# Self attention scores from two-part operands in one 64-row tile, with the value products of two key tiles issued together

### What does this kernel compute?

```python
def holo_linear(x, basis, phase, amp):
    resonance = jnp.einsum('bli,hi->blh', x, basis)
    w = amp * jnp.cos(phase)
    return jnp.einsum('blh,oh->blo', resonance, w)
...
q = split_heads(holo_linear(x, basis_q, phase_q, amp_q))
k = split_heads(holo_linear(x, basis_k, phase_k, amp_k))
v = split_heads(holo_linear(x, basis_v, phase_v, amp_v))
attn = jnp.einsum('bhqd,bhkd->bhqk', q, k) * scale
attn = jax.nn.softmax(attn, axis=-1)
out = jnp.einsum('bhqk,bhkd->bhqd', attn, v)
out = out.transpose(0, 2, 1, 3).reshape(Bsz, Ls, C)
return holo_linear(out, basis_o, phase_o, amp_o)
...
x = _layernorm(x + _L0_attn_ref(x, ...), axis=-1)
```

### What does the change do?

Queries and keys are kept as two parts each, high and low, 4-byte words of which the high part is rounded to the type fp32r that TensorE reads. The projection makes the two parts with two ScalarE reads and one VectorE subtraction, and stores each by one DMA. The stacks are float32 and hold 48 product rows (high and low, and one of them again) and two rows for the maximum, all in one 64-row tile. So one matmul makes a half of the scores where two accumulated before; the maxima's matmul is in fp32r too and has 48 rows. The ones are filled into 32 rows of each half of the key stack, and the loads of the first heads wait for that. Scores and maxima of a tile are issued S0, M1, M0, S1. The value products are issued two tiles at a time, behind the scores of the tiles 2, 4 and 6 and of tile 0 of the next slot. The transpose of the maxima is in fp32.

```diff
@@ -217,22 +217,22 @@
...
         full = sb("split_full", [P, NB, CH], F32)
-        parts = sb("split_parts", [P, NB, 3, CH], BF16)
+        halves = sb("split_halves", [P, NB, 2, CH], F32R)
         tmp = sb("cos_tmp", [96, 2, D], F32)
         ps = psum("ps_split", [P, NB, CH], F32)
         ps_res = psum("ps_res", [P, 2, CH], F32)
...
         stored = [sem(f"stored{r}") for r in range(NB)]
         v_made, v_read = sem("v_made"), sem("v_read")
         jobs = []
         for c in range(CHUNKS):
-            for which, dram, scale, order in ((0, G.q_dram, DH ** -0.5, (1, 0, 2)), (1, G.k_dram, 1.0, (2, 0, 1, 0))):
+            for which, dram, scale, order in ((0, G.q_dram, DH ** -0.5, (0, 1)), (1, G.k_dram, 1.0, (1, 0))):
                 for blk in range(2):
                     r = slice(HARM * which, HARM * which + HARM)
                     jobs.append(Job([(G.holo[r, 0, 0, blk * P:(blk + 1) * P], resT[r, c * CH:(c + 1) * CH])], CH, scale,
-                                    None, [(0, CH, view, t) for t, view in head_views(dram, order, c, blk)]))
+                                    None, head_views(dram, c, blk, order)))
         block = st.enter_context(nc.Block())
 
         @block.tensor
...
@@ -279,7 +283,10 @@
             link(dve.tensor_tensor(G.holo[0:HARM, 0, 1, :], G.holo[0:HARM, 0, 1, :], G.holo[0:HARM, 1, 1, :], ALU.mult))
             dve.tensor_tensor(G.holo[0:96, 0, 0, :], G.holo[0:96, 0, 0, :], G.holo[0:96, 1, 0, :],
                               ALU.mult).then_inc(w_made, 1)
-            split_rest(dve, jobs, full, parts, read, rest, split)
+            for j in range(len(jobs)):
+                dve.wait_ge(read, 2 * j + 2)
+                dve.tensor_tensor(halves[:, j % NB, 1, :], full[:, j % NB, :], halves[:, j % NB, 0, :].bitcast(F32),
+                                  ALU.subtract).then_inc(split, 1)
 
         @block.scalar
         def _(act):
@@ -293,7 +300,13 @@
             resonances(0)
             resonances(1)
             for c in range(CHUNKS):
-                split_read(act, jobs, ps, full, parts, made, read, split, stored, 4 * c, 4 * c + 4)
+                for j in range(4 * c, 4 * c + 4):
+                    act.wait_ge(made, j + 1)
+                    if j >= NB:
+                        act.wait_ge(split, j - NB + 1)
+                        act.wait_ge(stored[j % NB], 32 * (j // NB))
+                    for out in (full[:, j % NB, :], halves[:, j % NB, 0, :]):
+                        act.activation(out, ps[:, j % NB, :], ACT.Identity, bias=0.0, scale=jobs[j].scale).then_inc(read, 1)
                 if c + 2 < CHUNKS:
                     resonances(c + 2)
             for t in range(TILES):
@@ -304,7 +317,12 @@
 
         @block.sync
         def _(sp):
-            split_store(sp, jobs, parts, split, stored)
+            for j, job in enumerate(jobs):
+                sp.wait_ge(split, j + 1)
+                for part, dst in job.stores:
+                    sp.dma_start(dst, halves[:, j % NB, part, :].bitcast(F32)).then_inc(stored[j % NB], 16)
+            for r in range(NB):
+                sp.wait_ge(stored[r], 32 * len(jobs[r::NB]))
             sp.wait_ge(G.rest_in, 16 * 8)
 
 
@@ -454,32 +472,23 @@
             sp.dma_start(stack[r:r + DH, b * HEADS:(b + 1) * HEADS, 0:SK], src[kp, b]).then_inc(ready, 16)
 
 
-STACK_A, STACK_B = 4 * DH, 2 * DH + 2
-ROW_B = 2 * DH
+STACK = 3 * DH + 2
+ROW_MAX = 3 * DH
 TURN_UNITS = ["S00", "S01", "S10", "S11", "S20", "S21", "OUT", "S30", "S31", "MAX", "S40", "S41",
               "S50", "S51", "S60", "S61", "S70", "S71"]
 
 
-def load_pairs(sp, n, G, q_a, k_a, ready):
-
-    r = n.ring()
-    for block in range(4):
-        rows = slice(2 * DH * block, 2 * DH * (block + 1))
-        first = 2 * DH if block % 2 == 0 else DH
-        sp.dma_start(q_a[rows, r, :], G.q_dram[n.times(1), 0:2 * DH]).then_inc(ready[r], 16)
-        sp.dma_start(k_a[rows, r, :], G.k_dram[n.times(1), first:first + 2 * DH]).then_inc(ready[r], 16)
-
-
-def load_rest(sp, n, G, q_b, k_b, ready):
+def load_stacks(sp, n, G, q, k, ready):
 
     r = n.ring()
     for half in range(2):
-        rows, cols = slice(64 * half, 64 * half + 2 * DH), slice(half * CH, (half + 1) * CH)
-        sp.dma_start(k_b[rows, r, :], G.k_dram[n.times(1), 0:2 * DH]).then_inc(ready[r], 16)
-        sp.dma_start(q_b[rows, r, cols], G.q_dram[n.times(1), DH:3 * DH, cols]).then_inc(ready[r], 16)
-
-
-PAIR_LOADS, REST_LOADS = 8, 4
+        for stack, dram, again in ((q, G.q_dram, 0), (k, G.k_dram, DH)):
+            row = 64 * half
+            sp.dma_start(stack[row:row + 2 * DH, r, :], dram[n.times(1)]).then_inc(ready[r], 16)
+            sp.dma_start(stack[row + 2 * DH:row + ROW_MAX, r, :], dram[n.times(1), again:again + DH]).then_inc(ready[r], 16)
+
+
+STACK_LOADS = 8
 
 
 def stage_attention(nc, G, tag):
...
         neg_max = sb("neg_max", [P, 4, TPB], F32)
-        max_parts = sb("max_parts", [P, 4, 2, TPB], BF16)
-        max_rows = sb("max_rows", [2 * TPB, 4, P], BF16)
-        ident_b = sb("ident_b", [P, P], BF16)
...
@@ -555,13 +562,12 @@
                 sp.wait_ge(row_done, n.times(1, 1))
                 for half in range(2):
                     for part in range(2):
-                        row, first = 64 * half + ROW_B + part, TPB * part + NKT // 2 * half
-                        sp.dma_start(q_b[row:row + 1, r, half * CH:(half + 1) * CH],
+                        row, first = 64 * half + ROW_MAX + part, TPB * part + NKT // 2 * half
+                        sp.dma_start(q[row:row + 1, r, half * CH:(half + 1) * CH],
                                      max_rows[first:first + NKT // 2, r, :]).then_inc(rows_in[r], 16)
 
             def load(n):
-                load_pairs(sp, n, G, q_a, k_a, pairs_in)
...
@@ -571,6 +577,7 @@
                         sp.wait_ge(pv_done, (s + -1).times(NKT, NKT))
                     load(s + 3)
 
+            sp.wait_ge(rows_set, 2)
             for n in range(3):
                 load(Slot(0, n))
             rows(Slot(0, 0))
...
@@ -611,53 +617,40 @@
 
         @block.tensor
         def _(pe):
-            def tile(half, stack, rows):
-                return stack[64 * half:64 * half + rows]
-
-            def keys(stack, n, a, z):
-                return stack[:, n.ring(), a:z]
+            def tile(half, stack, n, rows, a, z):
+                return stack[64 * half:64 * half + rows, n.ring(), a:z].bitcast(F32R)
 
             def max_ready(n, m):
                 if m == 0:
-                    pe.wait_ge(pairs_in[n.ring()], n.turn(16 * PAIR_LOADS, 16 * PAIR_LOADS))
+                    pe.wait_ge(ready[n.ring()], n.turn(16 * STACK_LOADS, 16 * STACK_LOADS))
                 wait(pe, max_done, pos(n, (NKT, m - 1)))
 
             def max_half(n, m, h):
-                return pe.matmul(pm[:, m % 2, h * CH:(h + 1) * CH], tile(h, keys(q_a, n, m * P, (m + 1) * P), STACK_A),
-                                 tile(h, keys(k_a, n, h * CH, (h + 1) * CH), STACK_A), start=True, stop=True)
-
-            def pairs(s, t, h):
-                pe.matmul(ring[:, bank(f"S{t}{h}"), :], tile(h, keys(k_a, s, t * P, (t + 1) * P), STACK_A),
-                          tile(h, keys(q_a, s, h * CH, (h + 1) * CH), STACK_A), start=True, stop=False)
-
-            def remainder(s, t, h):
-                pe.matmul(ring[:, bank(f"S{t}{h}"), :], tile(h, keys(k_b, s, t * P, (t + 1) * P), STACK_B),
-                          tile(h, keys(q_b, s, h * CH, (h + 1) * CH), STACK_B),
-                          start=False, stop=True).then_inc(score_made, 1)
+                pe.matmul(pm[:, m % 2, h * CH:(h + 1) * CH], tile(h, q, n, ROW_MAX, m * P, (m + 1) * P),
+                          tile(h, k, n, ROW_MAX, h * CH, (h + 1) * CH), start=True, stop=True).then_inc(max_made, 1)
+
+            def score_half(s, t, h):
+                wait_bank(pe, s, f"S{t}{h}")
+                pe.matmul(ring[:, bank(f"S{t}{h}"), :], tile(h, k, s, STACK, t * P, (t + 1) * P),
+                          tile(h, q, s, STACK, h * CH, (h + 1) * CH), start=True, stop=True).then_inc(score_made, 1)
 
             def scores(s, t):
 
                 more = ahead_of(s, t)
                 if t == 0:
-                    pe.wait_ge(rest_in[s.ring()], s.turn(16 * REST_LOADS, 16 * REST_LOADS))
                     pe.wait_ge(rows_in[s.ring()], s.turn(64, 64))
-                wait_bank(pe, s, f"S{t}0")
-                pairs(s, t, 0)
+                score_half(s, t, 0)
                 if more:
                     max_ready(*more)
-                    max_half(*more, 1).then_inc(max_made, 1)
-                remainder(s, t, 0)
-                wait_bank(pe, s, f"S{t}1")
-                pairs(s, t, 1)
-                if more:
-                    max_half(*more, 0).then_inc(max_made, 1)
-                remainder(s, t, 1)
+                    max_half(*more, 1)
+                    max_half(*more, 0)
+                score_half(s, t, 1)
 
             def max_turn(n):
 
```

(62 more changed lines are left out.)

### Where does the old version spend its time?

The page is one execution under the profiler, slowest core; times in us unless marked ns, Lnnn a source line. Parts: engine busy times, 40 slices in busy tenths (PEclk is TensorE's granted clock), DMA queues, the critical chain, the costliest instruction groups (busy, mean ns, idle before and its releaser), DMA issues. The chain is left out here.

```text
span 1628.9 us, 27125 instructions
## 1 busy us (share of the span) xinstructions
PE 1306.4 (80%) x8413; PEld 737.7 (45%) x8413; DVE 1052.4 (65%) x2078; ACT 885.6 (54%) x1547; POOL 221.1 (14%) x386
## 2 busy tenths in 40 slices
PE   5589999999987277699989999979425668874885
PEld 1222333333234033578878788854114333343663
DVE  4588888888826276543356666626988557744547
ACT  3357777777765166475666757526512336543232
POOL 0000000000000011020020202023660100022400
PEclk9579999999997699799999999989767769986897
DMA  8522222222102321132233434300000431104001
GB/s 289 150 59 58 62 63 60 64 62 63 54 1 61 99 73 36 39 104 93 89 119 127 155 123 160 123 8 1 0 0 1 112 69 54 46 14 146 7 1 65
DMA packets 84763, 118.52 MB, mean 73 GB/s; under 512 B 24777, under 2 KB 53834, under 8 KB 84178
## 3 DMA queue, kind: packets, MB, share of 16 engines
q1 hardware_dynamic: 84306, 116.58, 23.0%
q0 software_dynamic: 384, 1.05, 0.2%
HBM read 98.01 MB, written 19.30 MB: 72 GB/s over the span
## 5 line engine op out<-in xcount | busy, mean ns | idle before, releaser
L761 DVE TENSOR_REDUCE a_neg_max<-a_ps_max 128x1 f32<-128x1024 f32 x256 | 312.2, 1223 | 47.1 <-PE a_ps_max L626 31.8
L718 ACT ACTIVATE AT<-a_ps_ring 128x512 f32<-128x512 f32 x512 | 277.9, 595 | 84.8 <-PE a_ps_ring L634 83.4
L1652 PE MATMUL f_ps_h<-f_h_hi,f_w_hi 128*128 128x512 f32 x640 | 252.4, 394 | 9.5 <-DVE f_w_lo L1643 4.4
L1652 PE MATMUL f_ps_h<-f_h_lo,f_w_hi 128*128 128x512 f32 x640 | 251.1, 392 | 0.0
L626 PE MATMUL a_ps_max<-a_k_pairs,a_q_pairs 64*128 64x512 bf16 x512 | 191.4, 396 | 15.7 <-DMA a_k_pairs<-k_parts 9.5
L669 PE MATMUL a_ps_out<-AT,a_values 128*32 128x256 f32 x2048 | 164.5, 393 | 4.8 <-ACT a_out_raw L735 3.9
L630 PE MATMUL a_ps_ring<-a_q_pairs,a_k_pairs 64*128 64x512 bf16 x512 | 164.2, 385 | 1.3 <-DMA a_q_rest<-a_max_rows 0.8
L634 PE MATMUL a_ps_ring<-a_q_rest,a_k_rest 34*128 34x512 bf16 x512 | 161.9, 381 | 0.0
L1643 DVE TENSOR_TENSOR f_w_lo<-w_raw,f_w_hi 128x1024 fp32r<-128x1024 f32 (+1 forms) x96 | 111.7, 1165 | 52.9 <-ACT f_w_hi L1638 52.8
L1652 PEld LDWEIGHTS f_ps_h<-f_h_hi,f_w_hi 128*128 128x128 f32 x640 | 121.4, 190 | 39.0 <-DVE f_w_lo L1643 4.8
L1652 PEld LDWEIGHTS f_ps_h<-f_h_lo,f_w_hi 128*128 128x128 f32 x640 | 121.3, 189 | 25.1
(11 more groups left out here) (342 smaller groups left out, 2378.3 us busy)
## 6 DMA issues: line engine op xcount, KB each, us to landing
w_raw<-in_ffn_units SPq DMA_DIRECT2D x80, 512.0 KB, 3.2
a_q_pairs<-q_parts SPq DMA_DIRECT2D x128, 64.0 KB, 1.8
a_k_pairs<-k_parts SPq DMA_DIRECT2D x128, 64.0 KB, 1.8
qx_parts<-p_split_parts SPq DMA_DIRECT2D x32, 192.0 KB, 2.4
k_parts<-ps_split_parts SPq DMA_DIRECT2D x32, 128.0 KB, 2.4
a_k_rest<-k_parts SPq DMA_DIRECT2D x64, 64.0 KB, 1.8
w_raw<-in_ffn_w SPq DMA_DIRECT2D x16, 256.0 KB, 2.6
wmat<-in_wmat SPq DMA_DIRECT2D x1, 3584.0 KB, 15.1
```

Source lines behind the costliest of these rows:

```text
L718: act.activation(probs[:, t % EB, h * CH:(h + 1) * CH], ring[:, bank(f"S{t}{h}"), :], ACT.Exp).then_inc(exp_done, 1)
L761: dve.tensor_reduce(neg_max[:, n.ring(), m:m + 1], pm[:, m % 2, :], AX_X, ALU.max, negate=True).then_inc(max_done, 1)
L1652: mm = pe.matmul(out, w[:, slot, wcols], x, start=(first and n == 0), stop=(last and n == len(pairs) - 1))
```

### What were the times without the change?

| | |
| --- | --- |
| time, median of 3 | 1629.65 us (1629.36 to 1633.19) |
| the profiled execution's own time | 1630.63 us, span 1628.9 us |
| busy over the span | PE 1306.4 us (80%), DVE 1052.4 us (65%), ACT 885.6 us (54%) |
| self attention's projection | about 18 us to 71 us of the span |
| self attention | about 71 us to 461 us |
| busy from 92.9 to 461 us (368.1 us) | PE 359.7, DVE 309.7, ACT 288.7 us, granted clock 0.99 |
| max matmuls L626, 64 rows, bf16 | 512, 191.4 us busy, mean 396 ns |
| score matmuls L630 and L634, 64 and 34 rows, bf16 | 512 and 512, 164.2 and 161.9 us busy |
| value matmuls L669, fp32 | 2048 records, 164.5 us busy |
| reductions L761 | 256, 312.2 us busy, mean 1223 ns |
| exponentials L718 | 512, 277.9 us busy, mean 595 ns; 84.8 us idle before them, 83.4 us for L634 |

### What was predicted before the run?

TensorE was taken to set attention's pace at 1.32 us per key tile; 0.1 us saved per tile, 0.8 us per head, made about 22 us over 32 heads, with start and projection cancelling: 1608 us, range 1588 to 1632.

### What happened to the run time?

The edit cost 3.8% of the run time.

The changed kernel takes 1690.33 us (median of 4, 1688.08 to 1696.04) against 1629.51 us before (median of 4, 1621.56 to 1633.19): ratio 1.0385, 95% interval 1.0339 to 1.0432. It is slower, and outside the range that was forecast. The execution profiled after has a span of 1694.3 us, of before 1628.9 us.

The account below looks back on a forecast made before the run.

Parts of the forecast that it names:

- The loads in the steady stretch: Self attention, each head's stack loads: no term for waiting on them; only loads at the start, behind the memsets, were counted.
- The double value products: Self attention: pairing saves 0.12 us TensorE per tile, but three banks leave ScalarE short; two tiles 2.45 us against 2.65.
- The two-part scores: Self attention scores: two matmul pairs per key tile instead of three, 0.22 us of TensorE less per tile.
- such loads hide: Self attention: 4-byte weight loads, 0.19 us in the feed-forward, should still hide behind the matmul pair before.
- The strongest rival: Self attention: 4-byte loads do not overlap, 0.38 us per pair, and ScalarE starves; 1655 us; slower in all 0.17.
- The start: Start: two memsets of 4096 elements cost about 8 us, cancelled by about 7 us back in the projection's store issue.
- 7 us back in the projection: Projection store issue: 8 stores per chunk instead of 14, about 7 us back over four chunks.

### Why was the prediction wrong?

The main cause of the slowdown is a late load. Self attention runs in 32 turns, one for each batch and head, called slots. The first maxima matmul of every head waits for all of that head's stack loads, and these are issued behind the row DMAs (those that carry the negated maxima of an earlier head into its query stack). In the profiled slots the matmul started 8.1 us after the start of those row DMAs before the change, without a wait, and 9.2 us after it in the changed kernel, where TensorE stood 1.5 us for the load; the granted clock then fell to half in part of the slots. Issuing the loads ahead of the row DMAs, with nothing else altered, took the changed kernel from 1690.3 to 1632.6 us and the clock in attention from about 0.90 to 1.00. One execution of the kernel before in which only the first maxima wait for more loads took 1717.9 us, with stands of 1.9 us in the mean and a clock of 0.92. So neither the new operands nor the double value products are needed for the loss. Without the late load the change gains nothing either (1632.6 against 1632.5 us): the loads issued first and the two-part scores bring 9.5 and 12.5 us, and the double value products cost 22.2 us.

Point by point:

- **The loads in the steady stretch.** The prediction counted the loads at the start of the stage, and nowhere else. This is the step that failed: the wait for a head's loads in the steady stretch was put at nothing, without a sum. The runs show 38.5 us of such waits in the changed kernel, and 57.8 us of its time tied to them. The numbers were in the trace before the change: the last needed load was issued at 308.46 us and the matmul started at 310.49, 2.0 us behind it, and such a load took 1.8 us to land. Five heads of the kernel before already waited for theirs, by up to 0.9 us. The transfers after are twice as large for half of them, they land in 2.9 to 3.0 us, and the first maxima now need all 768 KB of a head where they needed 512.
- **The clock.** It was not foreseen. Half of the 28 slots with loads took 12.45 to 13.09 us, mean 12.85, against 11.60 us with the loads first: 1.25 us for the stand. The other half took 14.61 us in the mean, 1.8 us more. Over 28 slots that is 14 x 1.25 + 14 x 3.0 = 60 us, of which some 35 us are the stands and 25 us the rest. The long slots are also those at the lower clock: a mean granted clock of 0.74 to 0.89 in each of them, and 1.00 in twelve of the 14 short ones; in one long slot the clock had a mean of 0.61 in the 8.2 us behind the stand. That the clock makes the rest is read from this and not isolated by a run. The Trainium skill, in "TensorE: Matmul & The Clock Gate", section "HAM oscillation — how this bites in real kernels", tells of a kernel where a wait for a DMA in every turn of the loop lets the clock fall each time. This case agrees in kind, and differs in that only about half of the turns lost it (14 of 28).
- **The double value products.** The forecast issued the value products of two tiles together and was right that this leaves ScalarE short, as the ring of score banks has three. It was wrong in the size: it put two tiles at 2.45 us, and with the loads first they took 2.70 (0.65 us until a bank is free, 0.43 to the values, 1.00 for these, 0.62 until ScalarE has the next scores). It gave 1.0 us for the values, as measured, and 0.5 us for the next scores, which took 0.62, 0.50 of it the score matmul's own record; for the rest it left 0.95 us without a working, and that took 1.08. Its sum does not come out either: 0.8 us per head over 32 heads are 25.6 us and not 22. It also took the pairing for a gain. Two products together do hold TensorE for 1.00 us instead of 2 x 0.57, but the pairing is a loss by itself: 28.6 us with three-part scores (1651.4 against 1622.8 us) and 22.2 us with two-part scores (1632.6 against 1610.4 us), both with the loads first. ScalarE stands 0.63 to 0.84 us in every two tiles there. That the three banks are the reason is read from the timeline, where the second half of the scores waits for an exponential to free a bank; no run has more banks.
- **The two-part scores.** They pay, less than the 0.22 us per tile of TensorE that the forecast put down. With single value products and the loads first a tile takes 1.23 us against 1.32, and the kernel 1610.4 against 1622.8 us. In the rows the second pair of matmuls starts 0.35 us behind the first, where bf16 pairs follow in 0.22: loads of 0.18 us each, two of one group spanning 0.29 us, stand between. The forecast said that such loads hide, from full-array loads of 0.19 us that follow each other every 0.22 us. Behind the value products they did not. Where a third pair follows directly, in the order with double values, it starts 0.23 us behind the second (301.83 and 302.06 us), with loads as long and in the same two row groups, so there they do hide. What sets the two cases apart was not isolated. The Trainium skill, in the same page, section "The mechanism", says that loads overlap running matmuls only where the row groups differ. Neither the third pair here nor the matmuls of the feed-forward, where full-array loads of 0.19 us fit into a pace of 0.22 us, bear that out.
- **The strongest rival.** It said that the loads of 4-byte weights do not overlap, so that each pair costs 0.38 us, and that ScalarE starves behind the double value products, and gave 1655 us. Much of that came: a pair behind value products cost 0.34 to 0.35 us, and ScalarE stood 0.63 us in every two tiles. With the loads first all this is in the kernel and it takes 1632.6 us, so the rival had much of the mechanism of the missing gain and a price some 22 us too high. The 58 us of the slowdown came another way, through the late load.
- **The start.** The forecast had 7 us back in the projection against 8 us for the longer memsets. ScalarE's last read of the split starts at 48.11 us instead of 57.22, 9.1 us earlier; two memsets of 3.47 us, with the loads behind them, take it back, and the first maxima matmul starts at 77.41 instead of 76.57 us. That step held, with 9.1 us back instead of 7.

### What carries over to other kernels?

Before a change to operands is costed by the engine that computes with them, follow the loads of the next round: from issue to the first matmul that waits, in the trace, and how much of that is slack. A stand of 1.5 us in each round of 11.6 us looks small beside the work, and here it cost 60 us, because it came in nearly every round and half of the rounds also ran at a lower clock. A change of issue order on the queue, two lines moved, was worth 58 us. And batching two steps of a pipeline saves changeover only if the ring between the engines can hold what the next engine eats meanwhile: with three banks, only two exponentials of 0.54 us were queued behind a value product of 1.0 us and its latencies.

### What did the runs show of the hardware?

- Transfers into the stacks of 128 KB took a median of 2.9 to 3.0 us to land where those of 64 KB had taken 1.8 us, and the 64 KB ones queued between them took 2.9 us as well. The Trainium skill, "DMA: Bandwidth & Descriptors", section "Anatomy of one DMA — SWDGE (gpsimd) path", gives, for DMAs issued by GpSimd, a fixed cost of about 2.0 us and the bytes over 436 GB/s. These were issued by SyncE. As an estimate from the term that the Trainium skill has there for the bytes, 64 KB more would take 0.15 us longer; the trace has 1.1 us. The measurement decides, and it is of transfers queued behind each other.
- Weight loads of 4-byte operands with 128 columns took 184 to 185 ns in the mean at full clock (the kernels with two-part scores and the loads first, 150 to 450 us), those of bf16 operands 93 to 95 ns (the kernels with three-part scores). As an estimate from the Trainium skill, "TensorE: Matmul & The Clock Gate", section "LDWEIGHTS (loading the stationary operand)", 128 columns take 107 ns; neither type agrees.
- Being busy did not by itself bring the clock back soon. With two-part scores, single value products and late loads TensorE was busy for 60.00 of 60 us at a granted clock of 0.50, at some 18.2 us a slot, in an execution of 1778.3 us; the other three of that kernel, 1724.0 to 1749.8 us, had a mean clock of 0.815 to 0.834 over the program, still under the 0.867 to 0.875 of the same kernel with double value products. With the loads first the same order ran at 10.7 us a slot and a clock of 1.00, but only after a start in which TensorE was busy for all 16 us from 100 to 116 us at 0.50; the double order had 0.95 and 1.00 in the two halves of that stretch. So the single order was the slower with late loads (median 1749.5 against 1690.3 us) and is the faster by 22 us with the loads first. What decides it stays open.
